# A decoder layer on one core: cross-attention scores taken from the residual, the second norm tile by tile, and a new order of all five engines

## The edit

**Scores from the residual.** Before, the residual x1 was normalized to `xl` and transposed, and the scores were `xl` times `gT`. Now x1 itself is transposed (`x1_columns`, `x1T`). The mean is removed in the weights: a new matmul (`query_centre`) centres Wq to `wqc`, from which `gT` is made. The factor 1/std is a per-row scale in the Exp of `softmax` (`scale=rstd3`), and `row_max` gets a second small instruction that multiplies the maximum by it. A tile's scores lie in other PSUM banks (`score_at`, `score_cols`), and `scores(t, a)` is issued in pieces.

**Second norm tile by tile.** `x2_moments(t)`, `rstd4_pow(t)`, `x2_norm(t)` and `xf_columns(t)` each take one tile; the copies behind them (`xf_high`, `xfT_copy`, `xf_low`) go in parts of three tiles and one, and `xf_high` reads PSUM itself. The first expert's third matmul alone waits for `xf_low`.

**Shared expert first.** Expert 0 is now the shared one, whose output is added without a router weight (`shared_add`); the bias term (`expert_bias`, `bias_add`) takes a slot of its own, the fourth (BIAS_SLOT = 3). The buffer of hidden activations `hid` has three places instead of two (DEEP = 3).

**Window attention.** In the first half TensorE sums all four products; in the second half VectorE adds pairs, both pairs in one instruction (`window_pairs`). `window_values` writes one normalized tile `vn`, and ScalarE spreads it into `ox` in two or four copies (`ox_copy`).

**Keys and loads early.** x is the first load on SyncE's queue, from an array that the host laid out by partition; the transposed copy of x is not loaded any more, but made by eight transposes on TensorE (`x_columns`) and two copies on ScalarE (`xT_copy`). Small constants come as three arrays instead of ten (`first`, `consts`, `late`); the experts' weights are laid out by partition. `keys` stand ahead of the channel transposes, `scores_side` between them and the qkv matmuls.

**GpSimd.** `xs` is formed between the two first powers; `w1_low` is cut in three (W1_CUTS), without its wait for the qkv matmuls; `xn` is made here, eight tiles, between the second and the third cut. w1_hi and w1_lo have memory of their own; `winT` lies in `hid` and `prT`, the transposed x in `acc`, ctx in `pr` and the bias in `ffn_hids`.

The core of the diff:

```diff
 # SyncE and ScalarE: loads
-            sp.dma_start(xT_sb[:], x_t).then_inc(ld_xT, 16)
...
+            for n, part in enumerate(PARTS):
+                sp.dma_start(x_sb[:, part, :], x[:, part, :]).then_inc(ld_x[n], 16)
+            sp.dma_start(consts_sb[:], consts).then_inc(ld_vec, 16)
+            sp.dma_start(ctx_sb, ctx).then_inc(ld_ctx, 16)
+            sp.dma_start(bias_sb, bias).then_inc(ld_bias, 16)
+            sp.dma_start(moe_w1_sb[:], moe_w1).then_inc(ld_w1, 16)
+            sp.dma_start(late_sb[:], late).then_inc(ld_late, 16)
...
 # GpSimd
+            def xn_tiles():
+                pool.wait_ge(rstd0_ready, 2)
+                for t in range(NT):
+                    pool.tensor_scalar(xn[:, t, :], x_sb[:, t, :], mv[:, t, 0:1], rstd0[:, t:t + 1],
+                                       ALU.subtract, ALU.mult).then_inc(xn_ready, 1)
...
+            def w1_low(a):
                 pool.wait_ge(w1_high_ready, 1)
-                pool.wait_ge(qkv_ps[0], 2)
-                pool.wait_ge(qkv_ps[1], 2)
...
+            rstd0_pow(0)
+            xs_begin()
+            rstd0_pow(1)
+            rstd1_pow(0)
+            rstd1_pow(1)
+            clear()
+            w1_low(0)
+            w1_low(1)
+            narrow()
+            xn_tiles()
+            w1_low(2)
...
 # ScalarE
+            def ox_copy(b, h):
...
+                for g in range(br["groups"]):
+                    r = slice(g * br["slots"], (g + 1) * br["slots"])
+                    act.activation(ox[b][r, 0:w, g * n:(g + 1) * n], vn[b][r].rearrange("p (i c) -> p i c", c=n),
+                                   ACT.Copy).then_inc(ox_ready[b], 1)
...
-                act.activation(pr[:, t % 2, 0:n], score_banks(t)[:, 0:n], ACT.Exp, bias=nmx[:, t:t + 1],
+                act.activation(pr[:, t % 2, 0:n], score_cols(t), ACT.Exp, bias=nmx[:, t:t + 1],
+                               scale=rstd3[h][:, t % TH:t % TH + 1],
                                accum_out=den[:, t:t + 1]).then_inc(p_ready, 1)
...
 # VectorE
+            def window_pairs(b, h):
+                settle()
+                dve.tensor_tensor(prod[b][:, 0:2, :], prod[b][:, 0:2, :], prod[b][:, 2:4, :],
+                                  ALU.add).then_inc(qk_ready[b], 1)
...
+                step(dve.tensor_reduce(nmx[:, t:t + 1], score_cols(t), AX.X, ALU.max, negate=True))
+                settle()
+                dve.wait_ge(rstd3_ready, h + 1)
+                dve.tensor_tensor(nmx[:, t:t + 1], nmx[:, t:t + 1], rstd3[h][:, t % TH:t % TH + 1],
+                                  ALU.mult).then_inc(max_ready, 1)
...
+            def x2_norm(t):
+                h = t // TH
+                dve.wait_ge(stats3, t + 1)
+                dve.wait_ge(rstd4_ready, t + 1)
...
 # TensorE
+            def query_centre():
...
+                mm(ps[:, 7, DI:DI + P], wqT_sb, down_sb[:, DI:DI + P]).then_inc(wqc_ps, 1)
+            def x_columns(a):
...
+                for t in range(4 * a, 4 * a + 4):
+                    last = pe.transpose(ps[:, 2 + a, (t % 4) * P:(t % 4 + 1) * P], x_sb[:, t, :], ident)
+                last.then_inc(xT_ps, 1)
...
                 mm(ps[:, c, :], w1_lo[:, e, cols], xf_hi[h][:], start=False, stop=False)
+                if e == 0:
+                    pe.wait_ge(xf_low_ready, 2 * (h + 1))
                 mm(ps[:, c, :], w1_hi[:, e, cols], xf_lo[h][:], start=False).then_inc(moe_h_ps, 1)
```

1046 lines of the change are left out of this document (610 added, 436 removed).

## What the kernel has to compute

```
x = x + attn(layernorm(x))             # two branches of windowed attention, then a feed-forward part
x = x + xattn(ctx, layernorm(x), Wq)   # causal cross attention
x = x + ffn(layernorm(x))              # 8 experts, the best 2 of each token, and a shared one

attn(x):  xi = rmsnorm(x @ down_w + down_b)                 # 128 -> 64 channels
          o1 = branch(xi[:, :32], window 10, shift 5)       # 8 heads of 4 channels each
          o2 = branch(xi[:, 32:], window 20, shift 10)
          x  = x + concat(o1, o2) @ up_w + up_b
          return x + gelu(rmsnorm(x) @ ffn_w1 + b1) @ ffn_w2 + b2
xattn:    q = x @ Wq.T;  k = v = ctx @ Wq.T
          return softmax(causal(q @ k.T / sqrt(128))) @ v
ffn:      p = softmax(x @ router_w + router_b), all but the two largest set to 0
          shared = gelu(x @ sw1 + sb1) @ sw2 + sb2
          return shared + sum_e p[e] * (gelu(x @ rw1[e] + rb1[e]) @ rw2[e] + rb2[e])
```

## Baseline

| | before |
|---|---|
| median of 3 runs | 192.82 us (191.74 to 194.45) |
| the profiled execution | 193.48 us, span 191.70 us |
| TensorE busy | 162.4 us (85%) |
| VectorE busy | 119.6 us (62%) |
| ScalarE busy | 85.4 us (45%) |
| GpSimd busy | 27.7 us (14%) |
| chain that ended last | TensorE 71%, VectorE 11%, ScalarE 6%, DMA 5%, issue 3%, SyncE's queue 2%, GpSimd 1% |

### Its profile

How to read it: one execution, slowest core, us unless ns; L and a number is a source line. 1 busy time by engine, 2 the same in 40 slices (tenths; PEclk the granted TensorE clock), 3 DMA queues, 4 the chain that set the end, 5 groups by cost and what they waited for, 6 DMA issues and landing times.

```text
span 191.7 us, 3278 instructions
## 1 busy us (share of the span) xinstructions
PE 162.4 (85%) x1280; PEld 130.8 (68%) x1280; DVE 119.6 (62%) x299; ACT 85.4 (45%) x141; POOL 27.7 (14%) x37
## 2 busy tenths in 40 slices
PE   0809989999959998558877869999999999999992
PEld 0804855598848565547555648878879897979981
DVE  6184998696995989963762774655425663624423
ACT  2032261751002326007656567859690775253250
POOL 2059300007600510020132200000002000000000
PEclk9999855999997999999999999999999999999998
DMA  5999500000000000000000000000000002000001
GB/s 145 251 235 334 139 0 3 0 3 3 0 0 0 0 0 5 0 0 0 0 0 0 5 0 0 3 0 0 0 3 0 0 0 58 1 2 3 0 2 55
DMA packets 6475, 5.99 MB, mean 31 GB/s; under 512 B 1009, under 2 KB 5563, under 8 KB 6460
## 3 DMA queue, kind: packets, MB, share of 16 engines
q1 hardware_dynamic: 5260, 5.17, 10.4%
q10 hardware_dynamic: 1200, 0.62, 1.2%
HBM read 5.26 MB, written 0.52 MB: 30 GB/s over the span
## 4 chain that ended last, share of the span: by engine, by line
PE 71%; DVE 11%; ACT 6%; DMA 5%; issue 3%; SPq 2%; POOL 1%; DVEq 0%; POOLq 0%
PE ps L1081 65%; DMA wq_sb<-in_wq 5%; ACT hid L622 2%; DVE ox L847 2%; PE ps L1315 2%; DVE prod L820 2%; DVE prod L790 2%; PE ps L1107 1%; DVE prod L827 1%; DVE stat L836 1%; ACT L622 1%; ACT L609 1%; ACT L586 1%; ACT xcT L556 1%; DVE prT L915 1%
## 5 line engine op out<-in xcount | busy, mean ns | idle before, releaser
L1081 PE MATMUL ps<-moe_w_sb,hid 128*128 128x128 f32 x288 | 34.8, 276 | 0.1
L1081 PEld LDWEIGHTS ps<-moe_w_sb,hid 128*128 128x128 f32 x288 | 33.7, 192 | 1.3 <-ACT hid L622 0.5
L622 ACT ACTIVATE hid<-ps,cols_sb 128x512 f32<-128x512 f32 x36 | 24.5, 687 | 22.5 <-PE ps L1081 22.2
L990 DVE SCALAR_TENSOR_TENSOR acc<-ps,wts,acc 128x128 f32<-128x128 f32 x72 | 20.3, 344 | 20.8 <-PE ps L1081 20.6
L1081 PE MATMUL ps<-prod,half_ident 128*128 128x400 f32 x36 | 16.8, 596 | 0.8 <-ACT winT L490 0.8
L1081 PE MATMUL ps<-xf_hi,w_hi 128*128 128x512 f32 x36 | 16.2, 449 | 1.4 <-ACT hid L622 1.1
L1081 PE MATMUL ps<-prod,ident 128*128 128x200 f32 x70 | 12.7, 335 | 2.5 <-DVE prod L827 2.2
L1081 PE MATMUL ps<-xf_lo,w_hi 128*128 128x512 f32 x36 | 14.2, 395 | 0.0
L1081 PE MATMUL ps<-xf_hi,w_lo 128*128 128x512 f32 x36 | 14.1, 392 | 0.0
L1081 PEld LDWEIGHTS ps<-prod,ident 128*128 128x128 f32 x70 | 11.7, 190 | 2.9 <-DVE prod L827 2.3
L790 DVE TENSOR_TENSOR prod<-qkv 128x800 f32<-128x800 f32 (+1 forms) x16 | 13.1, 867 | 0.1
(11 more groups left out here) (140 smaller groups left out, 271.0 us busy)
## 6 DMA issues: line engine op xcount, KB each, us to landing
moe_w_sb<-in_moe_w SPq DMA_DIRECT2D x1, 1152.0 KB
xT_sb<-in_x_t SPq DMA_DIRECT2D x1, 512.0 KB, 3.9
ctxT_sb<-in_ctx_t SPq DMA_DIRECT2D x1, 512.0 KB, 7.7
out<-acc SPq DMA_DIRECT2D x8, 64.0 KB, 1.6
hid<-in_bias SPq DMA_DIRECT2D x1, 369.7 KB
x_sb<-in_x ACTq DMA_DIRECT2D x1, 320.0 KB, 7.5
ffn_w_sb<-in_ffn_w SPq DMA_DIRECT2D x2, 128.0 KB, 6.2
x_sb<-in_x ACTq DMA_DIRECT2D x1, 192.0 KB, 8.6
```

Source lines behind the costliest of these rows:

```text
L622: act.activation(hid[:, k % 2, c, :], ps[:, c, :], ACT.Gelu, bias=cols_sb[:, i:i + 1]).then_inc(moe_h_ready, 1)
L990: dve.scalar_tensor_tensor(acc[:, g, :], ps[:, 2 + k % 2, t * D:(t + 1) * D], wts[h][:, t, e:e + 1], acc[:, g, :], ALU.mult, ALU.add).then ...
L1081: return pe.matmul(dst, lhs, rhs, start=start, stop=stop)
```

## Expected

The prediction saw experts bound by TensorE's matmuls, the window stage by VectorE and TensorE waiting in turn, the start by loads and a chain; 193.48 - 2.5 - 9.5 - 0 - 1 = 180.5 us, range 174.5 to 188.

## Timing with the edit

Change in run time: -6.9%.

The changed kernel takes 180.43 us (median of four runs, 178.19 to 181.66), 192.84 before; the ratio is 0.9312 with a 95% interval of 0.9195 to 0.9428. Ratios here leave out executions more than 1.5% above the fastest of their kernel, so they differ a little from the ratio of the medians. The forecast was 180.5. Its parts were not right in the same way: two were too hopeful and two too timid, and they cancelled. That the sum fell within 0.1 us is luck. The profiled execution took 181.66 us (span 179.90), the longest of the four.

What follows compares the result with a forecast made beforehand.

Steps and rivals of the forecast that it cites:

- A: Start to first window scores, 33.50 us before: -2.5 us, bounds -5.5 and +0.5, first scores at 31.
- load term: Start: x, loaded first, arrives at about 4.6 instead of 8.69 us; transposes and copies give back some 2.5 of 4.1.
- moving xn away: Start: xn's eight tiles, 2.14 us of VectorE ending where the first product starts, go to GpSimd; products start near 19.5.
- the fall of the level: Start: TensorE's clock drops to its lower level in the narrow qkv matmuls; first scores at 31 instead of 28.
- B: First window scores to first row maximum, 55.05 us before: -9.5 us to 45.5, bounds -13 and -2.
- Second-half products stand ahead of each reciprocal: Window stage: the new order covers VectorE's 4.0 us of waits for value sums; 3.5 us of idle left in all.
- rival of all or nothing: Window stage: TensorE stays at the lower level, the stage takes some 65 us, 200 us in all; chance 0.06.
- C: First row maximum to first expert matmul, 17.82 us before: 0, bounds -2 and +2; experts wait for the last tile.
- D: Experts: fewer table loads and a third hid buffer take 1 of TensorE's 2.5 us idle: -1, bounds -2.5 and +2.
- rival of the clock that holds: Start: TensorE keeps the higher level from the keys on, -5.5 us there, 177.5 us in all; chance 0.12.
- rival of the port: Window stage: GpSimd's w_lo and xn block VectorE's two-input instructions, 7 us lost, 187.5 us in all; chance 0.12.
- rival of the low start: Start: TensorE stays at the lower level to the products, scores at 34, +0.5 us, 183.5 in all; chance 0.08.

Runs made afterwards that it cites:

- e9: The changed kernel with x queued behind the context's 576 KB on SyncE again: 183.44 us, ratio 0.9387.
- e2: The changed kernel with xn's eight tiles back on VectorE, ahead of the first product: 179.43 us, ratio 0.9321.
- e1: The changed kernel itself, unaltered, run again for six more executions and another profile: 181.48 us (176.01 to 186.43).
- e11: The changed kernel with the narrow qkv matmuls of windows of 20 cut in two, dense matmuls between the pieces: 180.05 us, ratio 0.9347.
- e12: The changed kernel with three dense 128x512 matmuls added in TensorE's waits around 60 to 67 us: 178.99 us, ratio 0.9191.
- e7: The changed kernel with the first half's second-norm moments and normalizations all behind the fourth tile, transposes behind both feed-forward matmuls: 183.23 us, ratio 0.9468.
- e5: The changed kernel with the router's first-half Exp back between two gelus, with its own two table loads: 183.28 us (177.09 to 184.44).
- e8: The changed kernel with scores taken from the normalized residual again, order around it as before the change: 190.26 us, ratio 0.985.
- e3: The changed kernel without w_lo on GpSimd, TensorE reading the high part in its place: 180.47 us, ratio 0.9374.
- e4: The changed kernel with two dense 128x512 matmuls of zeros on TensorE at the very start: 180.91 us, ratio 0.9315.
- e13: The changed kernel with narrow qkv matmuls cut in two, three dense matmuls in TensorE's waits and two at the start: 182.39 us, ratio 0.9309.

## Looking back

### Why the prediction was right, and where it was not

**A, -2.5 forecast, -1.8 in this profile.** The steps came as worked out: x at 4.46 (4.6 forecast), the first products at 20.10 (19.5), the fall of the level in the qkv matmuls and first scores at 31.72 (31). The load term is confirmed by e9. One term was put on the path and is not: moving xn away. By e2 its 2.1 us are hidden, with or without the move. The fall was priced too high: it was to cost 3 us (31 against 28), but where it did not come the first scores stand at 30.58 (e1) and 30.19 (e2). In e1 the sums of products start at 24.20, where the prediction worked out 22.2.

**xn on GpSimd was mis-sized.** I priced eight tiles at 2.4 us by the elements of xs. The row of the group (busy us, mean ns), and one tile beside which VectorE stood idle:

```profile
L462 POOL TENSOR_SCALAR xn<-x_sb,mv,rstd 128x128 f32<-128x128 f32 x8 | 8.6, 1089 | 0.0
```

```profile
30.45 0.79 POOL L462 TENSOR_SCALAR xn<-x_sb,mv,rstd 128x128 f32<-128x128 f32 x1
```

By e2 it cost nothing: xn is wanted only at 59 us.

**B, -9.5 forecast, -5.5.** VectorE's work was sized well: 41.38 us where 42.0 was forecast, 1.5 of it the blocked sum. The idle time was not: 8.1 us (49.51 - 41.38) where 3.5 was forecast. VectorE's waits in that stage (waiter, what it waited for: us, times, longest):

```profile
DVE prod L952 <- ACT prod L618: 3.1, 3, 1.1
DVE prod L920 <- PE ps L1264: 2.3, 1, 2.3
```

The first row is the Exp between subtraction and weighting, three times and not twice: the third is ScalarE's table reload after the gelu (1.28 us from 71.57), and it comes only in the profiles where the level is low under the feed-forward matmuls; in e11 and e12, where it is not, the same row reads 2.0 us, twice. The second is the step that failed in its logic. "Second-half products stand ahead of each reciprocal" was to hide the value sums; but the first of these products writes the buffer that the value sum still reads, so it waits for the same matmuls as the reciprocal (4.0 us in the earlier trace rows), and the wait moved by one instruction. Behind it stands TensorE, on the chain without a break from 30.3 to 48.6 us and partly at the lower level. That level sets the size: in e1, where it was high under these value sums, the wait at the same place is 0.58 us, and 2.80 us stand ahead of a later reciprocal, behind e1's own low stretch (60.4 to 74):

```profile
45.57 0.99 DVE L920 TENSOR_TENSOR prod<-qkv 128x800 f32<-128x800 f32 x1 [0.58 <-PE ps L1264]
```

I had the low level as a rival of all or nothing (200 us), and a clock of 0.50 inside the window stage as a sign that the prediction is wrong. That sign came, in every profile of the new order, and by the line above the low level costs 1.26 us for each 0.01 of mean clock.

**C, 0 forecast, -1.2.** The step "the last tile is what the experts wait for" is true of the chain and missed the queue: by e7, norms in one block make TensorE wait four times and lose its level. Undone in the new order this edit costs 3.4 us, more than the 1.2 that the stage gained; no run shows what took the rest back.

**D, -1 forecast, -3.4.** The mechanism was right as far as e5 shows it, the size too small: of the 2.5 us that TensorE stood idle I took 1, and all of it went. e5 puts 1.15 us on the router's two table loads; which edits took the rest of the idle time no run shows. TensorE's busy time fell too, from 3.98 + 75.04 = 79.02 to 78.16; no run tells why.

**The residual scores were the largest of the edits undone and I gave them 1.1 us.** By e8 they carry, with the order around them, some 9 us in the new order: 3.7 in B, 6.3 in D less 1.1 in C. I counted the four norms as VectorE's work and not the chain behind them, moments, power, norm, transposes, that stood ahead of every score, twice.

**The sum** holds since B's miss of 4.0 and A's of 0.7 are nearly met by D's 2.4 and C's 1.2. That these four meet is luck. The rival of the clock that holds was real as well: it forecast 177.5, and the execution at 0.997 took 176.01. But it had put its gain in A, 28 for the first scores; in e1 and e2, without a low stretch behind the keys, they come more than 2 us later than that, and by the estimate under e1 most of what that execution gains on the first profile is in B. The rival of the port had its rows right and its price wrong: by e1, e2 and e3 the path does not feel it, and most of the block (2.8 of 4.3 us in the first profile) falls before the scores, as the prediction expected. The Trainium skill, SBUF — State Buffer, SBUF: two separate sides, says that the loser of that pair of ports stands still for a whole instruction; the 3.73 us beside w_lo, 2.24 without, agree. The rival of the low start gave 34 for the first scores, which did not come. On the rule that transposes are no activity for the clock (the Trainium skill, TensorE: Matmul & The Clock Gate, Part 4) the runs are not decisive: in the first profile of the changed kernel the level rose during the keys' matmuls, and not during eight transposes and sixteen narrow matmul instructions before them, but in e4 the narrow matmuls right behind the transposes ran faster. Transposes do follow the level: eight took 1.91 us in e4 and 1.05 in e13 behind the same dense start.

### What to carry to other kernels

Ask of an instruction that is put ahead of a wait whether it waits for the same thing: a shared buffer makes it no cover. An edit that takes links out of a chain is priced by the chain and by what TensorE loses while it waits, not by the busy time removed. Where executions of one kernel spread with the granted clock, as here, read that clock of each execution before comparing times. A fall that is absent from one profile is no proof of what removed it: look for it in every other profile first.
